# The turned copy of x from the host in a fused attention and expert kernel, with other buffers at its seam and end

## Chip, cores and metric

The kernel runs on one core of one Trainium2 chip. The time is the device's, in microseconds (us), from the start of the program to its end.

## What is computed

The input x has 32 sequences of 256 rows with 128 columns. It is normalised row by row to xn. The output is x + attention(xn) + experts(xn).

```
q, k, v = xn @ Wq.T, xn @ Wk.T, xn @ Wv.T             # 8 heads of 128
g   = -softplus(xn @ Wg.T + bg);  G = cumsum(g)        # per head, over time
lam = softplus(xn @ Wdl.T + Lparam)                    # per head and level of t - s
A   = (q k.T / sqrt(128)) * exp(G_t - G_s) * lam[level(t - s)]     # s <= t
attention = layernorm(A v @ Wo.T + xn) * ln_g + ln_b
xr  = rmsnorm(xn) * rms_w;  scores = softmax(xr @ gate_w.T)         # 8 experts
e   = argmax(scores)
experts = (silu(xr @ W1[e] + b1[e]) @ W2[e] + b2[e]) * max(scores)
```

## The kernel before, in words

Five instruction streams are written by hand, one for each engine: PE (TensorE), ACT (ScalarE), DVE (VectorE), POOL (GpSimd) and SP (the queue of plain transfers). They wait for one another by semaphores, and each runs in the order in which it is written.

**Start.** SP loads small constants, x in four parts of 16 tiles (a tile is 128 rows), the four weight matrices, and further constants. The router (`router`, L567, and `logit_group`, L580) makes the logits of all 64 tiles: PE turns four tiles of raw x with a transpose each, ACT copies them from PSUM (`turned_out`, L836), and PE multiplies them with the centred gate weights, in 16 groups of four. Between the groups stand the preparation of sequence 0: row statistics on DVE (`row_stats`, L1002), the normal rows on ACT (`normal_rows`), a turn of xn to xT_p, products of Wq with Wk and of Wv with Wo (`mn_products`) split in a high and a low half, the products Z of body 0, the decay's log and its scan, and `value_rows`. The last one sends the level values `p2` and the gate parts `pg` to DRAM and back to `val`, in another layout.

**Bodies.** Body b (0 to 31) does the attention of sequence b and prepares sequence b + 1. On PE it is: three argument products (`arguments`, L644), of which ACT makes the exponentials; three rounds of scores `sc`; the products u; the turn of sequence b + 2; Z of b + 1; and the weighing `acc` of u by `att` (L686). DVE multiplies scores and exponentials, takes low halves, makes the output's statistics and normalises it. POOL makes the gate parts, copies rows, and finishes the output (`finish`, L1379), which SP stores. Statistics and normal rows of later tiles are made four tiles per body.

**Sort and sends.** Body 0 to 3 carry the sort of rows by expert on DVE, cut in steps by `yield`; a body calls three. PE's two ranking products (`ranks`, L591) stand in body 0, and ACT copies them. From body 3 on POOL sends five tiles of rows to their slots in DRAM by indirect transfers (`send_rows`), up to body 15.

**Seam.** After body 15 come 72 tiles of experts (`experts`). Their row buffers `xs` and `xf` and the weight copy `w1cur` lie over `expo`, and `hT` and `xfT` over `att`. So SP waits for all weighing of body 15 before it asks for the first rows:

```
sp.wait_ge(av_done, 3 * HALF)
for q in range(NS):
    sp.dma_start(xs[:, q, :], rows_tiles[:, q, :]).then_inc(xs_in[q], 16)
```

**Bodies 16 to 31** have the same attention. POOL fetches the experts' rows of two pairs of tiles per body (`fetch_rows`, L1367) into `got`, and adds them in `finish`: scale by ln_g, add ln_b, add to `base`, scale the fetched rows, add them. At the very end stand `fetch_rows(31)` and `finish(31)`.

## Time and profile before

| | us |
|---|---|
| median of 3 runs (lowest, highest) | 821.13 (819.26, 823.68) |
| profiled execution, its own time | 828.64 |
| its span in the trace | 826.8 |
| PE busy in the span | 774.8 (94%) |
| ACT, DVE, POOL busy | 552.6, 576.4, 401.0 |
| mean granted clock of PE, full speed being 1 | 0.977 |

A stretch of the trace lists how long each engine was busy in it, and PE's granted clock as a share of 2.4 GHz, so 0.50 is 1.2 GHz. A line of the timeline gives start, duration, engine, source line and what is written from what; in square brackets stands how long the engine had idled before, and what ended the wait. One matmul of fp32 shows as two records.

### The profile page before, as it was taken

The page shows a single profiled execution, that of the slowest core. Times are in us where ns is not written, and L with a number is a line of the kernel's source. Part 1 is how long each engine was busy: PE and PEld are TensorE (multiplying, and loading weights), DVE is VectorE, ACT ScalarE, POOL GpSimd, SP SyncE. Part 2 cuts the span into 40 slices and gives each one's busy share as a digit, 9 for nine tenths or more (in the row PEclk, how much of TensorE's full clock was granted, in tenths as well). Part 3 has the DMA queues.
Part 4 walks back from the last instruction along what each step waited for, and adds up shares of the span by engine and source line. Part 5 has one row for each costly group of instructions (what it writes and reads, how often), then busy time and mean ns, then how long its engine had stood idle before and what let it go on. Part 6 is the DMA issues. An engine that isn't in the chain of part 4 may idle for free.

```text
span 826.8 us, 24755 instructions
## 1 busy us (share of the span) xinstructions
PE 774.8 (94%) x7084; PEld 704.3 (85%) x7085; DVE 576.4 (70%) x1373; ACT 552.6 (67%) x1646; POOL 401.0 (48%) x637
## 2 busy tenths in 40 slices
PE   6788999999999999979999999899999999999993
PEld 5777888888888889879989989788999989999983
DVE  5247998887888877745555555676887887787861
ACT  3466778888888887744555555676777777776761
POOL 0022437777766766520000000257677777777775
PEclk9888999999999999989999999999999999999997
DMA  8215453334334422232222222023333333333331
GB/s 264 78 46 124 121 138 115 106 104 113 113 102 121 126 82 77 74 100 60 61 59 60 58 61 58 24 78 100 92 109 96 87 89 95 99 105 95 95 97 38
DMA packets 101593, 76.90 MB, mean 93 GB/s; under 512 B 9400, under 2 KB 91309, under 8 KB 101555
## 3 DMA queue, kind: packets, MB, share of 16 engines
q1 hardware_dynamic: 97459, 67.91, 29.4%
q0 software_dynamic: 4096, 8.53, 3.4%
q8 instruction: 18, 0.29, 0.2%
q14 instruction: 20, 0.16, 0.1%
HBM read 41.54 MB, written 34.86 MB: 92 GB/s over the span
## 4 chain that ended last, share of the span: by engine, by line
PE 71%; DVE 10%; DMA 8%; issue 5%; ACT 4%; SPq 1%; DVEq 1%; POOL 0%; ACTq 0%; POOLq 0%
PE acc L686 13%; PE arg L741 9%; PE misc L545 6%; PE misc L547 6%; PE misc L546 6%; PE arg L658 5%; PE acc L751 5%; PE sc L545 4%; PE sc L547 4%; PE sc L546 4%; PE misc L751 4%; DMA gates_by_part<-pg 4%; DMA val<-gates_by_part 3%; PE acc L587 2%; PE sc L733 1%
## 5 line engine op out<-in xcount | busy, mean ns | idle before, releaser
L880 ACT ACTIVATE expo<-arg,negG 128x128 f32<-128x128 f32 x768 | 209.1, 385 | 60.1 <-PE arg L658 59.2
L686 PE MATMUL acc<-u,att 128*128 128x128 f32 x1536 | 191.8, 279 | 0.0
L686 PEld LDWEIGHTS acc<-u,att 128*128 128x128 f32 x1536 | 181.9, 194 | 0.5 <-issue 0.3
L936 ACT ACTIVATE att<-arg,b1t 128x128 f32<-128x128 f32 x288 | 82.3, 369 | 85.0 <-PE arg L741 85.0
L1088 DVE TENSOR_TENSOR att<-sc,expo 128x512 f32<-128x512 f32 x192 | 123.2, 684 | 11.8 <-ACT expo L880 10.4
L804 ACT CAST z_p<-misc 128x512 fp32r<-128x512 f32 x128 | 75.2, 588 | 51.8 <-PE misc L547 44.9
L1324 POOL COPY xnb<-xn_all 128x256 f32 (+1 forms) x32 | 13.4, 419 | 191.4 <-DMA y_by_slot<-got 173.9
L1041 DVE TENSOR_TENSOR z_p<-misc,z_p 128x512 fp32r<-128x512 f32 x128 | 85.0, 686 | 28.6 <-ACT z_p L804 28.6
L741 PE MATMUL arg<-att,expo 128*128 128x128 f32 x576 | 81.7, 286 | 1.3 <-DVE att L1252 1.3
L658 PEld LDWEIGHTS arg<-val,level 117*128 117x128 f16 x2144 | 65.1, 96 | 20.6 <-issue 19.3
L545 PE MATMUL sc<-z_p,xT_p 128*128 128x512 f32 x192 | 81.7, 426 | 0.3 <-DVE att L1088 0.3
L658 PE MATMUL arg<-val,level 117*128 117x48 f16 (+2 forms) x2144 | 70.9, 186 | 8.7 <-DMA val<-gates_by_part 8.1
L741 PEld LDWEIGHTS arg<-att,expo 128*128 128x128 f32 x576 | 71.6, 195 | 7.1 <-ACT att L936 5.2
L545 PE MATMUL misc<-xT_p,m_p 128*128 128x256 f32 x256 | 76.9, 300 | 0.7 <-DVE z_p L1041 0.7
L547 PE MATMUL sc<-z_p,xT_p 128*128 128x512 f32 x192 | 75.8, 395 | 0.0
L546 PE MATMUL sc<-z_p,xT_p 128*128 128x512 f32 x192 | 75.8, 395 | 0.0
L1376 POOL DMA_INDIRECT got<-y_by_slot,slotst x64 | 65.3, 1020 | 19.9 <-issue 19.7
L1364 POOL DMA_INDIRECT rows_by_slot<-rowst,slotst x64 | 63.9, 999 | 17.6 <-issue 15.8
L546 PE MATMUL misc<-xT_p,m_p 128*128 128x256 f32 x256 | 71.5, 279 | 0.0
L547 PE MATMUL misc<-xT_p,m_p 128*128 128x256 f32 x256 | 71.5, 279 | 0.0
L545 PE MATMUL misc<-n_p,xT_p 128*128 128x512 f32 x128 | 53.6, 419 | 6.3 <-DVE u L1053 6.2
L1248 DVE COPY expo<-wstage 128x512 f32 x72 | 30.8, 427 | 38.4 <-PE arg L741 29.4
(158 smaller groups left out, 1643.8 us busy)
## 6 DMA issues: line engine op xcount, KB each, us to landing
values_by_level<-p SPq DMA_DIRECT2D x32, 435.4 KB
val<-values_by_level SPq DMA_DIRECT2D x32, 435.4 KB
rows_by_slot<-rowst SPq DMA_DIRECT2D x3, 1584.0 KB, 9.1
...
```

Source lines behind the costliest of these rows:

```text
L545: nc.tensor.matmul(dst, lhs(0), rhs(0), start=True, stop=False)
L546: nc.tensor.matmul(dst, lhs(0), rhs(1), start=False, stop=False)
L547: return nc.tensor.matmul(dst, lhs(1), rhs(0), start=False, stop=True)
L658: mm = nc.tensor.matmul(arg[:, half, :, t - at:end - at], level[:, x:x + P], val[:, :, t:end], start=(t == at), stop=True, skip_group_chec ...
L686: mm = nc.tensor.matmul(acc[:, qt, :], att[:, n, h, :], u[:, ks, h * D:(h + 1) * D], start=(h == 0 and n < 2), stop=(h == H - 1 and n != 1))
L741: mm = nc.tensor.matmul(arg_bank[q % 2][:, t * P:(t + 1) * P], w1cur[:, q % 2, t * P:(t + 1) * P], xfT[:, q % 2, :], start=True, stop=True)
L751: mm = nc.tensor.matmul(ybank[q % 2], hT[:, q % 2, t * P:(t + 1) * P], w2[:, bass.ds(e, 1), t, :].rearrange("p a d -> p (a d)"), start=(t ...
L804: nc.scalar.copy(dst, src).then_inc(high_done, 1)
L880: ins = nc.scalar.activation(expo[:, m, h, :].rearrange("p (a c) -> p a c", a=2), arg[:, :, h, :], ACT.Exp, bias=negG[:, k, ks, h:h + 1])
L936: nc.scalar.activation(hT[:, q % 2, t * P:(t + 1) * P], arg_bank[q % 2][:, t * P:(t + 1) * P], ACT.Silu, bias=b1t[:, bass.ds(e, 1), t]).th ...
L1041: nc.vector.tensor_tensor(dst, src, as_f32(hi), ALU.subtract).then_inc(misc_used, 1)
L1088: nc.vector.tensor_tensor(att[:, n, 4 * half:4 * half + 4, :], sc[:, half], expo[:, m, 4 * half:4 * half + 4, :], ALU.mult).then_inc(mult_ ...
```

## The change

The host hands the kernel x a second time, turned (`xT`), and SP loads that in four parts of 2048 columns (`turned_x`): two into the room of w2, two into `wstage` once the weight products are made. The router then is only its products (`router`), 8 groups in the start and 8 in body 0. x itself comes in parts of 4, 12, 24 and 24 tiles, of which only the first stands ahead of the router's columns; the last two, most constants and the columns 2 and 3 are asked for after the first values. Row statistics of 4 tiles are made in the start and of 12 in body 0. The first gate parts go from POOL to DVE, the high halves of all weight products to ACT. The sort starts two calls later, its ranks move to body 1, and sends are six a body from body 4 to 14. `xs`, `xf` and `w1cur` get room of their own, and SP asks for the first rows in body 15. The wait for the experts' outputs moves into body 16. At the end POOL fetches the last rows early into `last`, and DVE adds them (`last_rows`, `last_sum`); ln_b goes into `base` ahead.

```diff
-PREPARE = ["T0", "DL0", "Z0", "Z1", "Z2", "Z3", "T1", "GT", "DL1"]
+PREPARE = ["T0", "DL0", "Z0", "Z1", "T1", "Z2", "Z3", "GT", "DL1"]
...
-FIRST, STEP = 16, 4
+FIRST, STEP, EARLY = 16, 4, 4
...
-SENDS, SENT0 = 5, 3
+SENDS, SENT0 = 6, 4
+SEND_END = SENT0 - (-NT // SENDS)
+X_TILES = ((0, EARLY), (EARLY, FIRST), (FIRST, 40), (40, NT))
...
+last = sb("last", [P, 4, D])
...
-stageT = [aflat[:, 512 * k:512 * k + 512] for k in range(2)]
-xs = eflat[:, 0:NS * XW].rearrange("p (k d) -> p k d", k=NS)
-xf = eflat[:, 528:528 + 2 * D].rearrange("p (k d) -> p k d", k=2)
-w1cur = eflat[:, 1024:1024 + 2 * F].rearrange("p (k f) -> p k f", k=2)
+turned_x = [t[:, 2048 * k:2048 * k + 2048] for t in (w2[:].rearrange("p e f d -> p (e f d)"), wstage[:].rearrange("p a b -> p (a b)"))
+            for k in range(2)]
+xs = sb("xs", [P, NS, XW])
+xf = sb("xf", [P, 2, D])
+w1cur = sb("w1cur", [P, 2, F])
@@ @block.sync
+    def tiles(c):
+        first, end = X_TILES[c]
+        sp.dma_start(xn_all[:, first:end, 0:D], x_dram[:, first:end, :]).then_inc(x_in[c], 16)
+    def columns(c):
+        sp.dma_start(turned_x[c], a["xT"][:, 2048 * c:2048 * c + 2048]).then_inc(xT_in[c], 16)
...
+    tiles(0)
     for dst, name in ((ident[:], "c_ident"), (gate[:, 0:E], "gate"), (rmsw[:], "rmsw")):
...
-    for c in range(1, 4):
-        chunk(c)
...
+    columns(0)
+    sp.dma_start(wstage[:], a["w4"].rearrange("k p d -> p k d")).then_inc(wstage_in, 16)
+    columns(1)
+    sp.dma_start(flat(level), a["c_level"].bitcast(F16)).then_inc(level_in, 16)
+    sp.dma_start(val[GR:KR].rearrange("p h t -> p (h t)"), a["c_causal"].bitcast(F16)).then_inc(level_in, 16)
+    tiles(1)
...
+    def first_rows():
+        for q in range(SENDS):
+            sp.wait_ge(row_out[q], 16 * sent(q))
+        for q in range(NS):
+            sp.dma_start(xs[:, q, :], rows_tiles[:, q, :]).then_inc(xs_in[q], 16)
...
+    sp.wait_ge(const_set, CONSTS)
+    value_rows(0)
+    sp.wait_ge(mn_full, 4)
+    columns(2)
+    columns(3)
+    tiles(2)
...
     load_base(0, 0, False)
     load_base(1, 1, False)
-    sp.wait_ge(const_set, CONSTS)
-    value_rows(0)
+    tiles(3)
...
         value_rows(b + 1)
+        if isinstance(b, int) and b == HALF - 1:
+            first_rows()
         if weights:
-            expert_weights(b - (SENT0 + 1))
+            expert_weights(b - 4)
         elif isinstance(b, int) and b < SENT0:
             zero_rows(b)
         store(b - 1, i - (1 - k), 1 - k, stored_half)
...
-    sp.wait_ge(mn_full, 4)
+    sp.wait_ge(logit_full, NG)
...
-    for q in range(SENDS):
-        sp.wait_ge(row_out[q], 16 * (HALF - SENT0 - (SENDS * (HALF - SENT0) - NT > SENDS - 1 - q)))
-    sp.wait_ge(av_done, 3 * HALF)
-    for q in range(NS):
-        sp.dma_start(xs[:, q, :], rows_tiles[:, q, :]).then_inc(xs_in[q], 16)
     for q in range(NS):
         sp.wait_ge(xf_done, q + 1)
         sp.dma_start(xs[:, q, :], rows_tiles[:, NS + q, :]).then_inc(xs_in[q], 16)
...
-    store(NB - 1, NB // 2 - 1, 1, True)
+    sp.wait_ge(last_step, 2)
+    sp.dma_start(out_dram[:, bass.ds(NB - 2, 2), :], base[:, 1, 2:4, :]).then_inc(base_out[1], 16)
+    sp.wait_ge(last_step, 7)
+    sp.dma_start(out_dram[:, bass.ds(2 * NB - 2, 2), :], base[:, 1, 0:2, :]).then_inc(base_out[1], 16)
+    sp.wait_ge(base_out[1], 16 * NB)
@@ @block.tensor
-    def router(c):
...
-        groups = range(c * NG // 4, (c + 1) * NG // 4)
-        pe.wait_ge(x_in[c], 16)
+    def router(groups):
...
         for j in groups:
+            c, at = divmod(j * GRP * P, 2048)
+            if at == 0:
+                pe.wait_ge(xT_in[c], 16)
             for n in range(GRP):
-                mm = nc.tensor.transpose(arg_bank[j % 2][:, n * P:(n + 1) * P], xn_all[:, j * GRP + n, 0:D], ident[:])
-            mm.then_inc(turned, 1)
-            if j > groups[0]:
-                logit_group(j - 1)
-        logit_group(groups[-1])
...
+                to = (j * GRP + n) * E
+                wide = min(P, NT * E - to)
+                mm = nc.tensor.matmul(acc[:].rearrange("p a d -> p (a d)")[:, to:to + wide],
+                                      turned_x[c][:, at + n * P:at + n * P + P], gate[:, 0:wide],
+                                      start=True, stop=True, skip_group_check=True)
+            mm.then_inc(logit_full, 1)
...
-        if n == 0 and isinstance(b, int) and b == 1:
+        if n == 0 and isinstance(b, int) and b == 2:
             pe.wait_ge(rank_out, 2)
...
+        if seam:
+            pe.wait_ge(yx_done, ST)
         if one:
             r_gt(b, c)
+        if first:
+            router(range(8, 12))
         arguments(b, k, 1, first)
         r_u(b, k, (2, 3))
         scores(b, k, 1, first, (0,))
         scores(b, k, 1, first, (1,))
         arguments(b, k, 2, first)
-        weigh(b, 0, first, first_heads)
+        if first:
+            router(range(12, NG))
+        else:
+            weigh(b, 0, first, first_heads)
         scores(b, k, 2, first)
         if two:
             r_turn(b, "T", b + 2)
+        if first:
+            weigh(b, 0, first, first_heads)
         if one:
             r_z(b, kn, (0, 1))
         if two:
...
         weigh(b, 0, first, last_heads)
...
-        if first:
+        if isinstance(b, int) and b == 1:
             ranks()
...
-        pe.wait_ge(yx_done, ST)
+        pe.wait_ge(xT_done, ST)
+        pe.wait_ge(h_done, FT * ST)
...
     gate_mean()
-    router(0)
+    router(range(0, 2))
+    r_turn(None, "T0", 0)
+    router(range(2, 3))
+    r_logits(None, "DL0", 0, "T0")
+    router(range(3, 4))
     mn_products()
-    r_turn(None, "T0", 0)
+    pe.wait_ge(mn_used, 1)
+    r_z(None, 0, (0, 1))
+    r_turn(None, "T1", 1)
+    router(range(4, 6))
+    pe.wait_ge(mn_used, 2)
+    r_z(None, 0, (2, 3))
+    r_gt(None, 0)
+    router(range(6, 8))
+    r_logits(None, "DL1", 1, "T1")
+    pe.wait_ge(level_in, 32)
     pe.wait_ge(mn_used, 4)
...
     body(0, 0, first=True)
@@ @block.scalar
+    def weights_high():
...
+        for k in range(4):
+            act.wait_ge(mn_full, k + 1)
...
         u_out(b, 1)
+        if first:
+            deviations(1, EARLY, FIRST - EARLY)
         exps(b, k, 1, first)
         if one:
             value_high(c)
+        if first:
+            rms(0, 0, EARLY)
+            rms(1, EARLY, FIRST - EARLY)
+            normal_rows(EARLY, READY - EARLY)
         u_out(b, 3)
         exps(b, k, 2, first)
+        if first:
+            act.wait_ge(logit_full, NG)
+            nc.scalar.copy(logit[:], acc[:].rearrange("p a d -> p (a d)")).then_inc(logit_out, 1)
+            rows(b)
...
-        if first:
+        if isinstance(b, int) and b == 1:
             act.wait_ge(rank_full, 1)
...
-    turned_out(0)
-    deviations(0, 0, FIRST)
...
+    deviations(0, 0, EARLY)
+    act.wait_ge(rstd_done, 1)
...
+    normal_rows(0, EARLY)
     turn(None, "T0", 0)
     act.wait_ge(wlog_in, 32)
...
-    turned_out(1)
-    z_out(None, range(4))
...
-    turned_out(3)
+    weights_high()
+    z_out(None, (0, 1))
+    turn(None, "T1", 1)
+    z_out(None, (2, 3))
     logits(None, "DL1")
...
     body(0, 0, first=True, early=True)
@@ @block.vector
+    def weights_low():
+        for k in range(4):
+            dve.wait_ge(mn_high, k + 1)
...
+    def first_gate_parts():
...
+        dve.wait_ge(scan_done, 1)
+        g, rest = gsum[GP:ZR, :], grest[GP:ZR, :]
+        nc.vector.tensor_scalar(pg[GP:ZR, 0, :], g, 1.0 / G_SCALE, None, ALU.mult).then_inc(gpart_step, 1)
...
+        nc.vector.scalar_tensor_tensor(out=rest, in0=pg[GP:ZR, 0, :], scalar=-G_SCALE, in1=g, op0=ALU.mult,
...
+        nc.vector.tensor_copy(pg[GP:ZR, 1, :], rest).then_inc(gpart_step, 1)
...
+        nc.vector.tensor_tensor(pg[GP:ZR, 2, :], rest, pg[GP:ZR, 1, :], ALU.subtract).then_inc(gpart_step, NGS - 3)
...
+    def last_rows():
...
+        for n, t in ((1, NB - 2), (0, 2 * NB - 2)):
+            for q in range(2):
+                dve.wait_ge(last_in[2 * n + q], 16)
+                part = base[:, 1, 2 * n + q, :]
+                nc.vector.scalar_tensor_tensor(out=part, in0=last[:, 2 * n + q, :], scalar=score[:, t + q:t + q + 1], in1=part,
...
+        dve.wait_ge(last_step, 4)
+        nc.vector.tensor_tensor(base[:, 1, 0:2, :], base[:, 1, 0:2, :], twice(lnb), ALU.add).then_inc(last_step, 1)
+    def last_sum():
+        dve.wait_ge(ln_step, 4 * NB)
+        dve.wait_ge(y_done, NB)
+        nc.vector.tensor_tensor(y[:], y[:], twice(lng), ALU.mult).then_inc(last_step, 1)
+        dve.wait_ge(last_step, 6)
+        nc.vector.tensor_tensor(base[:, 1, 0:2, :], base[:, 1, 0:2, :], y[:], ALU.add).then_inc(last_step, 1)
...
-        if stats:
-            row_stats(b + 1, FIRST + STEP * b, STEP)
+        if first:
+            dve.wait_ge(x_in[1], 16)
+            row_stats(1, EARLY, FIRST - EARLY)
+        elif stats:
+            row_stats(b + 2, FIRST + STEP * b, STEP)
         if not first:
...
             z_out(b, (2, 3))
+        if first:
+            dve.wait_ge(x_in[2], 16)
+            row_stats(b + 2, FIRST + STEP * b, STEP)
+            dve.wait_ge(x_in[3], 16)
         next(sorting, None)
...
+        yield
+        yield
         dve.wait_ge(w_in, W_IN)
...
+        yield
         yield
...
-    row_stats(0, 0, FIRST)
+    row_stats(0, 0, EARLY)
     split_weights()
     turn(None, "T0", 0)
     minus_abs(0)
-    z_out(None, range(4))
     softplus_scan(0)
+    first_gate_parts()
+    parts(0, True)
+    weights_low()
+    z_out(None, (0, 1))
     turn(None, "T1", 1)
-    parts(0, True)
+    z_out(None, (2, 3))
     gates_out(None, 0)
     minus_abs(1)
...
-    body(HALF - 2, 0)
+    body(HALF - 2, 0, sorting=sorting)
...
+    last_rows()
     statistics(NB - 1)
     normalise(NB - 1)
+    last_sum()
@@ @block.gpsimd
+    def fetch_last():
+        for q, t in enumerate((2 * NB - 2, 2 * NB - 1, NB - 2, NB - 1)):
+            nc.gpsimd.indirect_dma_start(out=last[:, q, :], out_offset=None, in_=y_dram,
+                                         in_offset=bass.IndirectOffsetOnAxis(ap=slot[:, t:t + 1], axis=0)).then_inc(last_in[q], 16)
...
+        if first:
+            gate_parts(1)
+            shifts(1, EARLY, FIRST - EARLY)
...
-            shifts(b, FIRST - STEP + STEP * b, STEP)
+            shifts(b + 1, FIRST - STEP + STEP * b, STEP)
...
+                    pool.wait_ge(row_out[q], 16 * sent(q, b))
             gate_parts(b + 1)
         if half:
             fetch_rows(b - 1)
-        elif not isinstance(b, int) or SENT0 <= b < HALF:
+            if isinstance(b, int) and b == NB - 1:
+                fetch_last()
+        elif not isinstance(b, int) or SENT0 <= b < SEND_END:
             send_rows(b)
...
-    shifts(0, 0, FIRST)
+    shifts(0, 0, EARLY)
...
-    gate_parts(0)
+    body(0, 0, 0, False, first=True)
     pool.wait_ge(w_in, W_IN)
-    body(0, 0, 0, False, first=True)
...
-    fetch_rows(NB - 1)
-    finish(NB - 1, NB // 2 - 1, 1, True)
@@ kernel
-"x": g["L0_attn_x"].reshape(NB * T, D),
+"x": g["L0_attn_x"].reshape(NB * T, D), "xT": g["L0_attn_x"].reshape(NB * T, D).T,
```

**PE, the start, up to body 0's preparation.** `acc<-gate` are the router's products, `arg<-ident,xn_all` its transposes, `sc`, `misc` or `arg<-wstage` the weight products, `misc<-ident,xnb` the turn of xn. Before:

```order
L565 MATMUL misc<-gate,ones 128x8
L574 MATMUL arg<-ident,xn_all 128x128 x8
L587 MATMUL acc<-gate,att 128x128 x4
L574 MATMUL arg<-ident,xn_all 128x128 x4
L587 MATMUL acc<-gate,att 128x128 x4
L574 MATMUL arg<-ident,xn_all 128x128 x4
L587 MATMUL acc<-gate,att 128x128 x8
L557 MATMUL sc<-wstage 128x128 x8
L557 MATMUL misc<-wstage 128x128 x8
L611 MATMUL misc<-ident,xnb 128x128 x2
```

Now, where `acc<-gate,w` reads the turned copy in the room of w2:

```order
L592 MATMUL misc<-gate,ones 128x8
L604 MATMUL acc<-gate,w 128x128 x8
L629 MATMUL misc<-ident,xnb 128x128 x2
L604 MATMUL acc<-gate,w 128x128 x4
L572 MATMUL misc<-xT_p,wlog_p 104x256
L573 MATMUL misc<-xT_p,wlog_p 104x256
L574 MATMUL misc<-xT_p,wlog_p 104x256
L604 MATMUL acc<-gate,w 128x128 x4
L584 MATMUL sc<-wstage 128x128 x8
L584 MATMUL arg<-wstage 128x128 x8
```

The transposes are gone, the turn of sequence 0 stands behind two groups, and its log products ahead of the weight products.

**ACT, body 0, from its second exponentials on.** `expo` are exponentials, `xn_all<-xn_all,shift,rstd` normal rows, `lnv`, `lnq` the logs of roots, `z_p` and `xT_p` high halves. Before:

```order
L880 ACTIVATE expo<-arg,negG 128x128 x8
L867 CAST p<-lnlam 72x6x43
L887 COPY u<-misc 128x512
L880 ACTIVATE expo<-arg,negG 128x128 x8
L804 CAST xT_p<-misc 128x256
L804 CAST z_p<-misc 128x512 x2
L849 ACTIVATE zz<-misc,zbias 104x256
L804 CAST z_p<-misc 128x512 x2
```

Now:

```order
L915 ACTIVATE expo<-arg,negG 128x128 x8
L902 CAST p<-lnlam 72x6x43
L849 ACTIVATE lnq<-msq,consts 128x4
L851 ACTIVATE xn_all<-lnq 128x4
L849 ACTIVATE lnq<-msq,consts 128x12
L851 ACTIVATE xn_all<-lnq 128x12
L857 ACTIVATE xn_all<-xn_all,shift,rstd 128x128 x4
L922 COPY u<-misc 128x512
L915 ACTIVATE expo<-arg,negG 128x128 x8
L956 COPY logit<-acc 128x512
L857 ACTIVATE xn_all<-xn_all,shift,rstd 128x128 x4
L836 CAST xT_p<-misc 128x256
```

Roots, eight normal rows and the logits' copy stand between the exponentials and ahead of the turn; the roots of 12 tiles (`lnv`, `rstd`) stand just ahead of the first row shown.

**The end: POOL before, DVE now.** `got` are the experts' rows, `base` the sum that is stored. Before, POOL's last rows are:

```order
L1371 COPY slotst<-slot 128x2
L1372 COPY slotst<-slot 128x2
L1328 TENSOR_TENSOR idle<-idle 1x1
L1376 DMA got<-y_by_slot,slotst 128x128 x4
L1383 TENSOR_TENSOR y<-y,lng 128x256
L1385 TENSOR_TENSOR y<-y,lnb 128x256
L1388 TENSOR_TENSOR base<-base,y 128x256
L1394 TENSOR_TENSOR got<-got,score 128x256 x2
L1399 TENSOR_TENSOR base<-base,got 128x256 x2
```

Now DVE's last rows are these; four sums `base<-last,score,base` stand ahead of them, and POOL ends with `finish` of body 30:

```order
L1177 TENSOR_TENSOR base<-base,lnb 128x256
L1153 TENSOR_TENSOR o<-acc,xn_all 128x256
L1156 BN_STATS ostats<-o 128x6 x2
L1143 TENSOR_TENSOR odif<-ostats 128x2
L1144 TENSOR_TENSOR osum<-ostats 128x4
L1146 TENSOR_TENSOR odif<-odif 128x2
L1147 TENSOR_SCALAR omean<-osum 128x2
L1149 SCALAR_TENSOR_TENSOR odev<-odif,osum 128x2
L1164 TENSOR_SCALAR y<-o,omean,orstd 128x128
L1165 TENSOR_SCALAR y<-o,omean,orstd 128x128
L1182 TENSOR_TENSOR y<-y,lng 128x256
L1184 TENSOR_TENSOR base<-base,y 128x256
```

The sum of body 31 moved from POOL's five operations to DVE, of which two stand behind the normalisation.

## Rows read from the trace of the kernel before

**Rows 1.** Stretches: span, busy us of PE, PEld, DVE, ACT, POOL; PEclk; DMA share; GB/s

```profile
52.00:75.00 23.00, 18.45 (x151) 15.82 (x152) 16.62 (x33) 14.26 (x41) 3.64 (x6) 0.80 0.30 82
...
165.50:184.20 18.70, 18.15 (x177) 16.28 (x177) 15.53 (x38) 15.44 (x47) 13.03 (x23) 1.00 0.38 110
```

**Rows 2.** Timeline of the start: start us, us, engine, line, operation, [idle before <-releaser]

```profile
2.31 0.89 SPq L409 DMA_DIRECT2D xn_all<-in_x  x1
...
8.32 3.19 DVE L1009 BATCH_NORM_STATS2 lnst<-xn_all 128x6 f32<-128x128 f32 x16 [1.98 <-DMA xn_all<-in_x]
...
10.19 2.08 PE L587 MATMUL acc<-gate,att 128*128 128x128 f32 x8
...
17.69 1.63 ACT L825 ACTIVATE xn_all<-xn_all,shift,rstd 128x128 f32<-128x128 f32 x4
...
39.06 1.16 PE L587 MATMUL acc<-gate,att 128*128 128x128 f32 x8 [1.19 <-ACT att L841]
...
44.16 1.03 DVE L1073 TENSOR_TENSOR p<-lnlam,p 72x258 f16<-72x258 f32 x1 [4.26 <-ACT p L867]
...
50.18 0.47 ACT L849 ACTIVATE zz<-misc,zbias 104x256 f32<-104x256 f32 x1 [1.58 <-PE misc L547]
...
52.69 0.69 DVE L1066 TENSOR_TENSOR_SCAN gsum<-ones,zz 8x256 f32<-8x256 f32 x1
...
53.77 1.03 PE L658 MATMUL arg<-val,level 117*128 117x48 f16 x23 [3.62 <-DMA val<-gates_by_part]
```

**Rows 3.** Timeline of bodies 0 to 4, all engines

```profile
54.83 2.18 ACT L880 ACTIVATE expo<-arg,negG 128x128 f32<-128x128 f32 x8 [1.19 <-PE arg L658]
...
70.50 1.28 DVE L1041 TENSOR_TENSOR z_p<-misc,z_p 128x512 fp32r<-128x512 f32 x2
...
73.16 0.61 PE L595 MATMUL arg<-onehot,before 128*128 128x512 bf16 x1 [2.79 <-DVE onehot L1181]
...
73.99 6.18 PE L686 MATMUL acc<-u,att 128*128 128x128 f32 x32
...
80.01 0.75 PE L658 MATMUL arg<-val,level 117*128 117x48 f16 x23
...
82.28 0.69 DVE L1053 COPY u<-misc 128x512 f32<-128x512 f32 x1
...
99.57 0.75 PE L658 MATMUL arg<-val,level 117*128 117x48 f16 x23 [0.73 <-DMA val<-gates_by_part]
...
156.91 0.75 PE L658 MATMUL arg<-val,level 117*128 117x48 f16 x23
```

**Rows 4.** Timeline of POOL in a settled body

```profile
205.00 0.96 POOL L1364 DMA_INDIRECT rows_by_slot<-rowst,slotst  x1 [0.30 <-issue]
...
211.65 0.68 POOL L1328 TENSOR_TENSOR idle<-idle 1x1 f32<-1x1 f32 x1 [2.87 <-ACT rstd L812]
```

**Rows 5.** Timeline of the seam between body 15, the experts and body 16

```profile
357.47 3.73 PE L686 MATMUL acc<-u,att 128*128 128x128 f32 x32
...
362.61 1.77 SPq L512 DMA_DIRECT2D expo<-rows_by_slot  x4
...
364.65 0.60 DVE L1242 TENSOR_SCALAR expo<-expo 128x128 f32<-128x128 f32 x2 [4.42 <-DMA expo<-rows_by_slot]
...
366.75 2.07 PE L741 MATMUL arg<-att,expo 128*128 128x128 f32 x8 [1.11 <-DVE att L1252]
...
382.67 1.14 PE L741 MATMUL arg<-att,expo 128*128 128x128 f32 x8
...
528.07 0.75 PE L658 MATMUL arg<-val,level 117*128 117x48 f16 x23 [0.49 <-DVE got L1259]
```

**Rows 6.** Timeline of the end

```profile
812.99 0.42 DVE L1103 TENSOR_TENSOR o<-acc,xn_all 128x256 f32<-128x256 f32 x1 [3.34 <-PE acc L686]
...
815.60 0.34 DVE L1115 TENSOR_SCALAR y<-o,omean,orstd 128x128 f32<-128x128 f32 x1
...
821.41 0.47 SPq L455 DMA_DIRECT2D out<-base  x1
```

132 lines of the change are left out of this document (51 added, 81 removed).

## Prediction

> **What bounds the kernel now.** I read the stage table first, then the timeline of the start, of the first bodies, of POOL, of the seam around the experts, and of the end. The stage table says where nothing can be had and where something can: in the settled loop PE is busy 18.15 of 18.70 us at granted clock 1.00, while from 52 to 75 us it is busy 18.45 of 23.00 at a mean clock of 0.80, a mix of 1.2 and 2.4 GHz [rows 1]. So the loop is PE's, and the edit hardly touches its matmuls. It touches three edges. At the start PE reaches the first argument matmul of body 0 only at 53.77, after a transfer of the first values [rows 2]. At the seam PE ends body 15 at 361.20 and begins the experts' hidden layer at 366.75, since DVE waited 4.42 us for rows that SP asked for at 362.61 [rows 5]. At the end DVE is done at 815.94, and the last store is issued at 821.41 after five POOL operations [rows 6].
>
> **The start.** Removed: 64 transposes, 16 ACT copies, and three quarters of x as a load ahead of the values. Half of the router's logits (8 of 16 groups) stay ahead of body 0. The new chain, step by step:
> - DVE is through with the gate at 6.3 as before, then 4 rows instead of 16: the 16 took 3.19 [rows 2], so 0.8, and 0.8 for the five short operations behind them: 8.0. Deviation, shift: 1.0 more; four normal rows 1.63 [rows 2], two of them 0.8; POOL's copy 0.4: rows ready to turn at 10.4.
> - PE has two router groups ahead of that turn. They need the first MB of turned x, issued at about 3.6 behind six smaller loads. A MB of x issued at 2.31 was there at 8.32, so 6.0 [rows 2]: 9.7. One group took 2.08 at 10.19 and 1.16 at 39.06 [rows 2]; PE comes from idleness, so I take 2.08: 13.8. Turn, ACT's high and DVE's low half 1.2, with a third group beside them to 16.0, the log products 0.7: 16.7.
> - From ACT's bias step to the end of the scan it took 50.18 to 53.38, 3.2 [rows 2]: 19.9. Gate parts are now four DVE operations. No row of before shows them there; they cost over nothing and under 2.8, four at the scan's 0.69 [rows 2]. I take 1.6, four at the 0.42 of a DVE sum over 256 columns [rows 6], to which they are nearest: 21.5. Value parts 1.03 [rows 2]: 22.5.
> - From the end of these parts (45.19) to the first argument matmul (53.77) it took 8.58, almost all two transfers after one another [rows 2]: body 0 starts at **31.1**. Some 5.5 MB stand ahead in SP's queue; at 1 MB in 3 us they are through at about 22, so they just don't add.
> - A second chain runs beside it: ACT's high halves of the weight products stand behind its value step (20.8 to 23.2), DVE's four low halves behind its value parts (to 25.3), then Z, the second turn, Z, the log products of body 1: **31.4**. The later counts, against 53.77: −22.4. Bounds: 26.8 if the groups run at 1.0 and the turned x comes sooner; 37 if the transfers collide and the products run at half speed. By the Trainium skill (DMA: Bandwidth & Descriptors, Anatomy of one DMA) a transfer costs about 2.0 us and its bytes at 436 GB/s. That would put the first MB 4.4 us behind its issue, and the start 1.6 us earlier than I count. The row with 6.0 decides for me, since more loads are on their way now than then.
>
> **Body 0.** ACT sets its end: before, it ran nearly without a gap from 54.83 on, and DVE's last low half of Z ended at 71.78, 18.0 after the start [rows 3]. ACT now gets in between: deviations of 12 rows 0.53, two roots 1.1, eight normal rows 3.26, the logit copy 0.58, so 5.5. Its first exponentials start some 0.8 later behind the start, and the second wait 1.4 for the four router groups that PE has ahead of their arguments. 7.7, so Z ends at 31.4 + 25.6 = 57.0 against 71.78: −14.8. (Bounds 5.5 and 12, the latter if the groups cost 2.08.) From there to DVE's first u copy of body 1 it was 10.5, with 2.79 of PE's wait for the one-hot rows and two rank copies in it [rows 3]. Now twice four rows of statistics 4.3, the first sort step 1.4, scan 1.2, statistics of the output 2.6: 9.5. **−15.8** when body 1 is under way.
>
> What SP now asks for behind the first values (2.1 MB of turned x, 3.1 MB of x, constants and base rows, 5.8 MB in all) keeps the queue until about 49, and body 1's value transfers, asked for at 43, stand behind it. With 3.5 us each for the two they end at 56. PE wants them at 57.8, so this is hidden, with a cover of 2 us; beyond it the lateness counts in full.
>
> **Bodies 1 to 4** took 76.9 together, 80.01 to 156.91, where four settled ones take 75 [rows 1, 3]. Sort and ranks now fall into them: the rank copies of ACT (1.2) and their two matmuls move from body 0 to body 1, and DVE's sort steps fall two calls later, so bodies 1 to 3 hold the matching of ranks that 0 to 2 held. +1.8; bounds −1 and +5.
>
> **Sends.** Six in a body instead of five cost POOL 1.26 more, 0.96 and 0.30 of issue. It then idled 2.87 for ACT's deviations [rows 4], which hides it; its store stands behind SP's value transfers. Without that cover it would be 11 times that, 14 us. I count nothing. The zeroing of rows is four transfers of three quarters the size: same bytes, nothing.
>
> **Seam.** SP asks for the first rows right after body 16's value transfers, at about 358.3, and not at 362.61; they land 2.0 later, and DVE is free of the scores at 360.3. So rows are scaled at 360.6 to 361.2, and with the weight copy and the turned rows as before the hidden layer starts at 362.7: −4.05. PE then has waited about 1.5 us instead of 5.5. After the long wait its first eight records took 2.07, later ones 1.14 [rows 5]; if the clock stays up, some 2.5 us more are saved on the first three such groups. I count half, −1.2 (bounds 0 and −2.7). The way out is worth nothing: PE's wait of 0.49 for DVE [rows 5] goes, but ACT's table load ends later than that. One sort step now falls into body 14, which also makes the scores: +1.0 (bounds 0 and 1.5).
>
> **End.** DVE does the last sum itself: two operations on 256 columns at 0.42 [rows 6] from 815.94, 0.1 for the turns, so one store is issued at 817.0 and none after it, against 821.41: **−4.4**. The four row sums ahead need the last gathers. POOL issues these before it finishes body 30, at about 807; they land by 810, DVE adds until 811.9, and body 31's statistics begin at 812.99 [rows 6]. That cover is 1.1 us; beyond it each us of delay counts in full. POOL's finish of body 30 moves back by 5.1, its store to 812, still ahead.
>
> Sum: −14.0 up to body 4, −5.2 and +1.0 at the seam, −4.4 at the end: **−22.6**. The profiled execution took 828.64 (span 826.8), so 806.0; against the median of the runs shown, 821.13, that is **798.5**.
>
> **Rivals.**
> 1. The start is shorter: groups at 1.0, turned x 1.6 sooner, and the groups in body 0 hide behind ACT: start at 27, body 0 +5.5. Another −6.6: 792. For it: the groups at 39.06 [rows 2]. Against: PE begins from idleness.
> 2. The early bodies give more back. DVE enters body 1 behind its own queue (statistics of 12 and 4 rows, a sort step), PE stalls at the third u product, and 6 to 8 us of the gain go: 805. For it: 82.28 for the first u copy [rows 3], where PE was already waiting. Against: it then waited for the one-hot rows too, which is gone.
> 3. The start gains nothing: the third and fourth MB of turned x, asked for only after the first values, hold PE in the middle of body 0 until it has lost what it won. Only seam and end stay: −8.6, 812.5, and with the early bodies 817 or so.
> 4. The other side: PE's clock. After its wait for the first values PE ran body 0 at a mean of 0.80, and the 32 records after the wait for ranks took 6.18 against 3.73 at the seam [rows 1, 3, 5]. The edit takes PE's filling work out of the start and puts more waits into it. Each us of work at 1.2 GHz that ran at 2.4 adds one us, and a body holds 18 us of it. If bodies 0 and 1 ran wholly low, 36 us less the 5 that are lost already: 829.5, slower. It decides from 22.6 us of such work on. Against it: in the rows before, the clock came back within body 0, and the wait for ranks goes. The Trainium skill (TensorE: Matmul & The Clock Gate, HAM oscillation) says that a kernel whose matmuls wait for data again and again falls back to the low clock each time. Here that would be this rival.
>
> **How the numbers follow.** Forecast (794 to 803): 0.50. Rival 1 (785 to 794): 0.20. Rival 2 (803 to 811): 0.20. Rival 3: 0.06. Rival 4: 0.04. 788 to 808 leaves out the lower part of rival 1, the upper of rival 2, and rivals 3 and 4: about 2 in 10. A measurement of this kernel tells about 0.5% (4 us) from no change. Faster by more than that: the first three and most of rival 3, 0.94; within it 0.03; slower 0.03.
>
> **What would show it.** Right: the first argument matmul at 29 to 34 and not 53.77; Z of body 0 done at 54 to 60; PE at the first hidden layer within 2 us of body 15's last product; the last store issued about 1.1 us after DVE's normalisation; loop bodies still 18.7. Wrong: body 1 or 2 over 23 us (rival 2), PE waiting in body 0 for turned x (rival 3), a granted clock under 0.7 over the first two bodies (rival 4), or loop bodies over 19 us, which would mean that the sixth send is not hidden.

## The result, and the profile after

The changed kernel took **791.95 us** (median of 4 runs, 790.44 to 794.01) against 821.16 of the kernel before (4 runs, 819.26 to 823.68): ratio 0.9612, 95% interval 0.9575 to 0.965, 29.2 us less. The forecast was 798.5 and 22.6 less. In the same kernel's second set of runs (below) the ratio was 0.9625. The profiled execution took 790.44, span 788.6. Before's had 826.8, so the spans differ by 38.2: before's profile lay 7.5 above its own median, the one after 1.5 below.

The start of the changed kernel, timeline (start, duration, engine, line, operation, idle before):

```profile
8.68 3.67 PE L604 MATMUL acc<-gate,w 128*128 128x128 f32 x16 [2.54 <-DMA w<-in_xT]
...
12.40 1.06 PE L604 MATMUL acc<-gate,w 128*128 128x128 f32 x8
...
16.60 0.69 DVE L1116 TENSOR_TENSOR_SCAN gsum<-ones,zz 8x256 f32<-8x256 f32 x1
...
17.32 0.29 DVE L1079 TENSOR_SCALAR pg<-gsum 8x256 f16<-8x256 f32 x1
...
18.95 1.03 DVE L1123 TENSOR_TENSOR p<-lnlam,p 72x258 f16<-72x258 f32 x1
...
28.55 0.74 PE L676 MATMUL arg<-val,level 117*128 117x48 f16 x23 [0.61 <-DMA val<-gates_by_part]
```

PE gets the first MB of turned x 5.0 us behind its issue (3.70), does two router groups in 3.67 and the third in 1.06, and the first argument matmul comes at 28.55, against 53.77 [rows 2]. SP's queue (SPq) behind the first values, same kernel:

```profile
27.68 9.37 SPq L499 DMA_DIRECT2D kP<-in_c_kP  x1
...
43.07 0.71 SPq L418 DMA_DIRECT2D xn_all<-in_x  x1
...
43.83 3.27 SPq L482 DMA_DIRECT2D values_by_level<-p  x1
...
47.15 2.64 SPq L484 DMA_DIRECT2D gates_by_part<-pg  x1
...
53.52 0.31 SPq L488 DMA_DIRECT2D val<-values_by_level  x1
...
53.87 0.79 SPq L490 DMA_DIRECT2D val<-gates_by_part  x1
```

One issue of a small constant (L499) holds SP for 9.37 us, with 3.5 MB (the second half of turned x and 1.5 MB of x) just issued ahead of it; most issues elsewhere take 0.3 to 0.5. Body 1's values (L482) are asked for at 43.83, as soon as the last 1.5 MB of x is, and are back only at 57.5. What PE and DVE do meanwhile:

```profile
50.88 3.73 PE L704 MATMUL acc<-u,att 128*128 128x128 f32 x32
...
52.41 0.86 DVE L1047 BATCH_NORM_STATS2 lnst<-xn_all 128x6 f32<-128x128 f32 x4
...
57.60 0.76 PE L676 MATMUL arg<-val,level 117*128 117x48 f16 x23 [2.99 <-DMA val<-gates_by_part]
...
61.12 0.69 DVE L1103 COPY u<-misc 128x512 f32<-128x512 f32 x1
```

PE is through with body 0 at 54.61 and waits 2.99 for the values. DVE is done with Z of body 0 and goes on at 52.41, and begins the first u copy of body 1 at 61.12, against 71.78 and 82.28 [rows 3]. The seam:

```profile
336.69 3.73 PE L704 MATMUL acc<-u,att 128*128 128x128 f32 x32
...
337.53 1.78 SPq L477 DMA_DIRECT2D xs<-rows_by_slot  x4
...
340.54 0.48 DVE L1324 TENSOR_SCALAR xf<-xs 128x128 f32<-128x128 f32 x2 [1.10 <-DMA xs<-rows_by_slot]
...
340.97 0.43 PE L760 MATMUL sc<-ident,xf 128*128 128x128 f32 x2 [0.55 <-DVE xf L1324]
...
342.43 1.16 PE L768 MATMUL arg<-att,w1cur 128*128 128x128 f32 x8 [1.02 <-DVE att L1334]
```

The hidden layer starts 2.0 us behind body 15's last product (340.42), at full clock, against 5.55 and 2.07 for the first group [rows 5]. The end:

```profile
785.06 0.34 DVE L1165 TENSOR_SCALAR y<-o,omean,orstd 128x128 f32<-128x128 f32 x1
...
785.51 0.43 DVE L1182 TENSOR_TENSOR y<-y,lng 128x256 f32<-128x256 f32 x1
...
785.97 0.42 DVE L1184 TENSOR_TENSOR base<-base,y 128x256 f32<-128x256 f32 x1
...
786.42 0.37 SPq L564 DMA_DIRECT2D out<-base  x1
```

The last issue ends at 786.79, the span at 788.6, 1.8 later. Before, the last issue ended at 821.88 [rows 6] and the span 4.9 later.

Where the time went, by PE's first argument matmul of a body. The second pair are two later profiles, of a kernel that runs like the one before (own_buffers_alone) and of the changed kernel (changed_again), both within 0.6 us of their own medians:

| less, us, up to | predicted | first pair | second pair |
|---|---|---|---|
| body 0 | 22.4 | 25.2 (53.77, 28.55) | 24.9 (54.09, 29.19) |
| body 5 | 14.0 | 21.5 (156.91, 135.42) | 18.2 (156.46, 138.30) |
| body 15 | 13.0 | 20.3 (342.18, 321.88) | 16.7 (340.88, 324.20) |
| body 16 | 18.2 | 30.2 (528.07, 497.86) | 25.6 (526.31, 500.72) |
| body 31 | 18.2 | 30.5 (798.45, 767.92) | 24.4 (796.88, 772.46) |
| the end | 22.6 | 38.2 | 32.0 |

### The profile page after: what moved, and what is told of

It is laid out like the page before. It is cut to its first block, busy times and chain, and to the rows that moved or that the text cites. A ratio compares the mean times of both kernels' runs of the same rounds, so it can differ in the third digit from the quotient of the medians.

```text
span 788.6 us, 24497 instructions
## 1 busy us (share of the span) xinstructions
PE 753.8 (96%) x7019; PEld 685.9 (87%) x7021; DVE 579.1 (73%) x1387; ACT 545.5 (69%) x1636; POOL 393.1 (50%) x621
## 4 chain that ended last, share of the span: by engine, by line
PE 70%; DVE 11%; DMA 6%; issue 4%; SPq 4%; ACT 3%; DVEq 1%; ACTq 0%
PE acc L704 14%; PE arg L768 9%; PE misc L572 6%; PE misc L574 6%; PE misc L573 6%; PE arg L676 5%; PE sc L572 5%; PE acc L778 4%; PE sc L574 4%; PE sc L573 4%; DMA gates_by_part<-pg 4%; PE misc L778 3%; DMA val<-gates_by_part 2%; SPq L499 1%; DVE att L1138 1%
## 5 line engine op out<-in xcount | busy, mean ns | idle before, releaser
L704 PE MATMUL acc<-u,att 128*128 128x128 f32 x1536 | 189.3, 276 | 0.0
L704 PEld LDWEIGHTS acc<-u,att 128*128 128x128 f32 x1536 | 179.3, 192 | 0.3
L1409 POOL COPY xnb<-xn_all 128x256 f32 (+1 forms) x32 | 15.1, 472 | 188.1 <-PE misc L574 169.4
L768 PE MATMUL arg<-att,w1cur 128*128 128x128 f32 x576 | 80.0, 282 | 1.3 <-DVE att L1334 1.2
L676 PEld LDWEIGHTS arg<-val,level 117*128 117x128 f16 x2144 | 64.8, 96 | 18.8 <-issue 14.2
L768 PEld LDWEIGHTS arg<-att,w1cur 128*128 128x128 f32 x576 | 69.7, 191 | 7.5 <-ACT att L981 3.9
L1461 POOL DMA_INDIRECT got<-y_by_slot,slotst x60 | 61.7, 1028 | 18.9 <-issue 18.9
L1330 DVE COPY w1cur<-wstage 128x512 f32 x72 | 30.8, 428 | 37.2 <-PE arg L768 28.3
```

The lines of the kernel that those rows point to most:

```text
L676: mm = nc.tensor.matmul(arg[:, half, :, t - at:end - at], level[:, x:x + P], val[:, :, t:end], start=(t == at), stop=True, skip_group_chec ...
L704: mm = nc.tensor.matmul(acc[:, qt, :], att[:, n, h, :], u[:, ks, h * D:(h + 1) * D], start=(h == 0 and n < 2), stop=(h == H - 1 and n != 1))
L768: mm = nc.tensor.matmul(arg_bank[q % 2][:, t * P:(t + 1) * P], w1cur[:, q % 2, t * P:(t + 1) * P], xfT[:, q % 2, :], start=True, stop=True)
```

## The experiments

Nine kernels were timed against the kernel before on the same chip. Three more (end_two_stores, end_pool_op and bodies_written_out) ran once each, for their profile, and only distances inside that profile are used.

| kernel | median, us | ratio to before (95%) |
|---|---|---|
| tail_alone | 819.37 | 0.9917 (0.9885 to 0.9949) |
| seam_alone | 818.95 | 0.9929 (0.99 to 0.9959) |
| own_buffers_alone | 826.82 | 1.0012 (0.9983 to 1.0041) |
| queue_shorter | 793.75 | 0.9625 (0.9595 to 0.9654) |
| changed_again | 794.48 | 0.9625 (0.9593 to 0.9657) |
| queue_and_stats | 794.3 | 0.963 (0.9599 to 0.9661) |
| queue_stats_rows | 791.96 | 0.9593 (0.9561 to 0.9625) |
| router_ahead | 800.48 | 0.9702 (0.967 to 0.9734) |
| filled_wait | 792.53 | 0.9593 (0.956 to 0.9626) |

### The end

**tail_alone** is the kernel before with `last`, `fetch_last`, `last_rows`, `last_sum` and SP's two last stores, as in the diff of the change.

> The kernel before with the new end alone. Theory A (only the POOL operations after the normalisation go): one store about 1.0 us after DVE's normalisation, 4.4 us less, about 816.7 as a median, ratio 0.9946. Theory B (the 7.7 us by which the ends of the two profiles differ are all the edit's; 3.1 of them lie behind the issue of the last store, 4.92 against 1.81): 813.5, ratio 0.9907, and 1.8 us from the end of the last issue to the end of the span. By A that stretch has no part in it and the 4.92 was one execution's.

Theory B: 0.83% of 825.2 are 6.8 us, nearer to its 7.7. Theory A's 4.4 lie just inside the interval's edge, so the trace decides. The last issue ended at 816.31, the span at 818.1: 1.8 us and not 4.9, so 3.1 us more go behind the last store. Two further kernels ask what these are.

**end_two_stores**

```diff
-            sp.wait_ge(last_step, 2)
-            sp.dma_start(out_dram[:, bass.ds(NB - 2, 2), :], base[:, 1, 2:4, :]).then_inc(base_out[1], 16)
             sp.wait_ge(last_step, 7)
             sp.dma_start(out_dram[:, bass.ds(2 * NB - 2, 2), :], base[:, 1, 0:2, :]).then_inc(base_out[1], 16)
+            sp.dma_start(out_dram[:, bass.ds(NB - 2, 2), :], base[:, 1, 2:4, :]).then_inc(base_out[1], 16)
```

> The changed kernel with both last stores issued behind the last sum, as the kernel before has them. After the end of the last issue the span goes on for 4.9 us in three kernels with the old end and for 1.8 in three with the new one. Theory A (the second store makes the difference): 4.9 again, the span 3.5 us longer than with one. Theory B (POOL's own end: its last instruction ended 5.9 us ahead of the end of the span in all kernels with the old end): 1.8, and the span longer by the second issue alone, 0.45.

The last two stores of this kernel; its span is 794.2:

```profile
791.48 0.37 SPq L562 DMA_DIRECT2D out<-base  x1
...
791.90 0.47 SPq L563 DMA_DIRECT2D out<-base  x1
```

It is 1.83 us from the end of the last issue (792.37) to the end of the span: theory B, the second store is not the cause.

**end_pool_op**

```diff
             body(NB - 1, NB // 2 - 1, 1, True, more=False)
+            pool.wait_ge(last_step, 7)
+            carry_wait()
```

> The changed kernel with one 1x1 addition on POOL that waits for the last sum. Theory B (the program ends a fixed time behind POOL's last instruction): the addition ends some 0.3 us behind DVE's sum and the span 5.9 us behind that, so 4 us longer than in the changed kernel, and 5.8 from the end of the last issue's start on, though the stores are the same. Theory A (the second store): nothing changes, 1.8 us behind the last issue.

The end of this kernel; its span is 798.4:

```profile
792.19 0.37 SPq L564 DMA_DIRECT2D out<-base  x1
...
792.24 0.18 POOL L1413 TENSOR_TENSOR idle<-idle 1x1 f32<-1x1 f32 x1 [6.43 <-DVE base L1184]
```

One 0.18 us addition on POOL, while SP issues the very same store, brings back 4 us: the span ends 5.98 behind POOL (792.42) and 5.84 behind the issue. Theory B. With the old end POOL's last addition ended 5.9 us ahead of the span's end too (820.91 of 826.8 in the kernel before). So in these kernels the program ends 1.8 us behind SP's last issue or 5.9 behind POOL's last operation, whichever is later, and the edit took POOL out of that.

### The seam

**seam_alone** is the kernel before with own `xs`, `xf`, `w1cur`, `first_rows` and the moved wait of PE; **own_buffers_alone** has only the buffers:

```diff
-        xs = eflat[:, 0:NS * XW].rearrange("p (k d) -> p k d", k=NS)
-        xf = eflat[:, 528:528 + 2 * D].rearrange("p (k d) -> p k d", k=2)
-        w1cur = eflat[:, 1024:1024 + 2 * F].rearrange("p (k f) -> p k f", k=2)
+        xs = sb("xs", [P, NS, XW])
+        xf = sb("xf", [P, 2, D])
+        w1cur = sb("w1cur", [P, 2, F])
```

> The kernel before with the new seam alone (own buffers, SP's early rows, the moved wait of PE; still five rows in a send). Theory A (the wait and the low clock behind it): hidden layer about 2.0 us behind body 15's last product and not 5.5, and 2.5 us from the first groups at full clock: 6.0 less, about 815, ratio 0.993. Theory B (the experts' loop itself runs faster with buffers of its own, 2.12 against 2.17 us per tile in the two profiles): 9.9 less, about 811.3, ratio 0.988.

> The kernel before with xs, xf and w1cur in buffers of their own and nothing else; SP still asks for the first rows when body 15 is through. Theory A (the wait and the clock): hidden layer still 5.5 us behind the last product, groups at 2.07 first, no change, 821. Theory B (the place of the buffers sets the loop's pace): 3.4 less, 817.7, with 2.12 us per tile.

By the medians theory A in both: 5.9 us less, and nothing. The profile of seam_alone shows one half of it. From body 15's first arguments to body 16's it takes 181.3 against 185.4 in own_buffers_alone, 4.1 less: the hidden layer starts 2.42 behind body 15's product and not 5.39, and body 16's arguments come 0.99 behind the start of the last projection and not 1.65. The clock behind the wait was low here too (columns as in rows 1):

```profile
361.63:365.00 3.37, 3.37 (x17) 3.37 (x18) 1.78 (x6) 1.14 (x4) 0.00 (x0) 0.56 0.51 141
```

Between hidden layer and last projection it takes 158.8 (before 159.7), and the changed kernel 154.4. The clock accounts for a part of that, in the first tiles. But the changed kernel's loop of four tiles is faster in every later pass too, though the instructions are the same. PE in own_buffers_alone, the turn of a tile's rows (L733) at the start of two passes, and the projection (L751) between:

```profile
429.35 0.32 PE L733 MATMUL sc<-ident,xf 128*128 128x128 f32 x1
...
430.93 1.00 PEld L751 LDWEIGHTS acc<-w,att 128*128 128x128 f32 x8 [0.29 <-issue]
...
438.27 0.33 PE L733 MATMUL sc<-ident,xf 128*128 128x128 f32 x1
```

A pass takes 8.92, and the first weight load of one projection a pass waits 0.29 for nothing but issue. What sets the faster kernels apart for PE is new code ahead of this loop, so the loop lies in another place.

**bodies_written_out** (the kernel before, PE only)

```diff
-            body(1, 1)
-            with pe.Fori(1, HALF // 2) as i:
+            for b in range(1, 4):
+                body(b, b % 2)
+            with pe.Fori(2, HALF // 2) as i:
```

> The kernel before with bodies 2 and 3 of PE written out, as the changed kernel has them, and nothing else: PE's instructions are the same, only the place of its later code moves. In the experts' loop four tiles (one pass) take 8.90 to 8.93 us in four kernels with the old start, and 8.69 to 8.73 in two with the new one; the difference sits at one projection, whose first weight load waits 0.26 for issue in the slower ones. Theory A (the place of the code): the pass changes, to about 8.7. Theory B (something else of the new start or of the sends): it stays at 8.9.

The same rows of this kernel:

```profile
425.96 0.33 PE L733 MATMUL sc<-ident,expo 128*128 128x128 f32 x1
...
427.37 0.99 PEld L751 LDWEIGHTS acc<-w,att 128*128 128x128 f32 x8
...
434.69 0.32 PE L733 MATMUL sc<-ident,expo 128*128 128x128 f32 x1
```

8.73 a pass, and the wait is gone: theory A. Over the whole loop the changed kernel's faster passes make 2.8 to 3.1 us (worked out below), of which no step of the prediction knew. By the Trainium skill (Runtime: NRT & Kernel Launch, Instruction fetch mechanics) a taken branch to code outside an engine's window of prefetched instructions stalls it. This run agrees so far as moving the code alone took the wait away; that the wait was a fetch, no run here shows.

### The start

**queue_shorter**

```diff
             load_base(1, 1, False)
-            tiles(3)
...
             value_rows(1)
+            tiles(3)
...
-                    dve.wait_ge(x_in[3], 16)
+                if isinstance(b, int) and b == 3:
+                    dve.wait_ge(x_in[3], 16)
```

> The changed kernel with the last quarter of x asked for behind body 1's first value transfers (DVE's wait for it moved to the end of body 3). Theory A (SP's full queue holds body 1's values): 1.5 MB less ahead of them, the values land by about 51, the first argument matmul of body 1 moves from 57.6 to 54.6 and the time falls by 3.0, to about 789, ratio 0.961. Rival (DVE is late next): the argument matmul comes at 54.6 too, but DVE's first u copy stays near 61, PE waits for it at the third u product, and the time stays within 1 us of the changed kernel's 792.

The rival. SP's issue of the values takes 0.40 here and not 3.27, and body 1's argument matmul stands right behind body 0's last product, at 55.48. So the queue did hold it. Then, in this kernel:

```profile
55.48 0.75 PE L676 MATMUL arg<-val,level 117*128 117x48 f16 x23
...
62.12 0.68 DVE L1103 COPY u<-misc 128x512 f32<-128x512 f32 x1
...
62.87 0.80 PE L572 MATMUL misc<-n_p,xT_p 128*128 128x512 f32 x1 [2.88 <-DVE u L1103]
```

PE waits 2.88 for DVE's first u copy, which comes 8.68 behind Z of body 0 as before (8.71). Stretches of this kernel (columns as in rows 1) show what followed:

```profile
55.40:60.00 4.60, 4.58 (x62) 3.74 (x60) 4.40 (x12) 4.17 (x14) 3.85 (x9) 1.00 1.13 288
60.00:65.00 5.00, 2.13 (x5) 1.77 (x6) 4.79 (x18) 2.73 (x11) 1.53 (x3) 0.71 0.51 114
65.00:70.00 5.00, 5.00 (x39) 3.93 (x38) 3.80 (x6) 2.46 (x8) 2.06 (x3) 0.60 0.00 0
70.00:75.00 5.00, 5.00 (x40) 4.70 (x39) 3.36 (x7) 3.31 (x10) 0.40 (x1) 1.00 0.39 95
```

PE's clock fell to 0.71 and 0.60, and body 2 began 24.2 us behind body 1, not 18.8 as in the first profile.

**queue_and_stats** and **queue_stats_rows** go on from there, with **changed_again** beside them:

```diff
-                elif stats:
+                elif stats and not (isinstance(b, int) and b == 1):
                     row_stats(b + 2, FIRST + STEP * b, STEP)
...
                     normalise(b - 1)
+                if isinstance(b, int) and b == 1:
+                    row_stats(b + 2, FIRST + STEP * b, STEP)
```

and, in the second of them, in SP's body 15:

```diff
-                value_rows(b + 1)
                 if isinstance(b, int) and b == HALF - 1:
                     first_rows()
+                value_rows(b + 1)
```

> The changed kernel as it is, as the measure for the three beside it on the same chip: ratio 0.961 as before, within 0.957 to 0.965; body 1's first argument matmul 29 us behind that of body 0.

> The shorter queue again, and besides DVE takes the statistics of body 1's four rows (3.0 us) behind the first products of body 1 and not at its head. Theory A (two waits stood one behind the other: SP's queue, then DVE's own): the first u copy of body 1 comes about 3 us earlier, PE waits under 0.5 us for it and its clock stays at 1.00; body 2 starts 44.9 to 46 us behind body 0, not 47.9, and the time falls by 2 to 3 us under the changed kernel's on the same chip, ratio about 0.958. Rival (DVE's work of body 1 only moves): the wait turns up later in body 1 or in body 2, and the time stays within 1 us.

> As the one before, and SP asks for the experts' first rows ahead of body 16's value transfers and not behind them. DVE waited 1.1 us for these rows in the changed kernel, so the hidden layer starts 0.9 to 1.1 us earlier behind body 15: 1.0 us under the kernel beside it, ratio about 0.957. Rival: body 16's values or the stores behind them come later and cost as much: nothing.

Against 794.48 the first took 794.3: the rival again. Body 1's arguments came at 54.07, and body 2's came 49.1 us behind body 0's, not 49.9. PE waited 1.27 for the u copy, and 1.84 later in the body for DVE's products. DVE's work of the early bodies only moves; in body 2 it was busy 19.4 of 20.2 us. But theory A's clock of 1.00 was missed too. A stretch of body 1 and the whole of it in this kernel:

```profile
66.00:70.00 4.00, 3.73 (x14) 3.18 (x15) 3.21 (x6) 0.37 (x1) 0.40 (x1) 0.61 0.25 61
...
54.07:77.63 23.56, 20.45 (x181) 17.99 (x179) 20.11 (x46) 16.60 (x50) 8.49 (x17) 0.93 0.61 155
```

PE was busy for 20.45 us in body 1, against 18.51 at a clock of 1.00 in the first profile of the changed kernel. So of the time won ahead of body 1, about 3 us went into waits for DVE and 2 into the low clock. The second kernel took 791.96. Its hidden layer starts 0.55 behind body 15 and not 2.1, 1.5 us less and more than expected; the intervals overlap, so this rests on the trace.

**router_ahead**

```diff
+            sp.wait_ge(mn_full, 4)
+            columns(2)
+            columns(3)
             value_rows(0)
...
-            router(range(6, 8))
+            router(range(6, NG))
...
-                if first:
-                    router(range(8, 12))
...
-                if first:
-                    router(range(12, NG))
```

> The changed kernel with the second half of the router ahead of body 0 again: SP asks for the third and fourth MB of turned x ahead of the first values, and PE does groups 8 to 15 before body 0. Theory A (the half inside body 0 saves what PE does there): body 0 starts 6 to 9 us later, at 35 to 37, and PE has 7.4 us less to do in it, but ACT and DVE have as much as before and set its end: 4 to 6 us longer in all, ratio 0.967. Rival (body 0 is PE's, and body 1's values come late anyway): body 0 gets shorter by all of it and the time stays within 1.5 us.

6.0 us more than changed_again in the medians: theory A. The two profiles differ by 3.6 (spans 796.8 and 793.2). PE works without a gap from 28.5 on and starts body 0 at 35.68, 6.5 later. Body 0 takes 24.77 against 29.23. Then body 1 takes 22.99 against 20.63, with 2.89 of PE's wait for the u copy. So body 2 begins 4.4 later. PE's mean clock, 0.93 in both bodies against 0.97 and 0.87, has a part in these numbers. Having half the router inside body 0 is worth 3.6 us by the profiles and 6.0 by the medians.

**filled_wait** has twelve products ahead of body 1's arguments, which overwrite them, and asks for the experts' first rows ahead of body 16's values, as above:

```diff
+                if isinstance(b, int) and b == 1:
+                    pe.wait_ge(exp_done, 3)
+                    for _ in range(12):
+                        nc.tensor.matmul(arg_bank[0], n_p[:, 0, 0:P], n_p[:, 0, 0:512], start=True, stop=True)
                 arguments(b, k, 0, first)
```

> The changed kernel with two edits far apart: PE does twelve 128x128x512 products of the kernel's weights into the argument bank (2.8 us at full clock, overwritten by the arguments) while it waits for body 1's first values, and SP asks for the experts' first rows ahead of body 16's values. Theory A (in body 1 the clock that falls in this wait costs, where it falls): body 1 runs at granted clock 1.00 and takes 18.8 to 19.3 us as in the first profile of the changed kernel, where it stayed up, and not 20.6 as in the second, where it fell to 0.50; the hidden layer starts 0.6 us and not 2.1 behind body 15. About 1 us less on average for the first and 1.5 for the second: ratio 0.959. Rival (DVE is the bound of body 1 whatever PE's clock): body 1 takes 20 us or more at full clock, and only the seam gains: ratio 0.961.

Theory A. Stretches of the wait and behind it, first in changed_again, whose PE idled 3.71 there:

```profile
54.70:58.40 3.70, 0.01 (x1) 0.00 (x0) 3.50 (x11) 1.51 (x4) 3.27 (x8) 0.79 0.78 223
58.40:62.00 3.60, 3.58 (x29) 3.03 (x30) 2.70 (x11) 2.49 (x10) 1.86 (x3) 0.50 1.03 236
62.00:66.00 4.00, 4.00 (x36) 3.29 (x35) 2.13 (x5) 1.91 (x8) 0.00 (x0) 0.79 0.00 0
66.00:70.00 4.00, 4.00 (x42) 3.38 (x41) 3.93 (x8) 4.00 (x14) 2.33 (x3) 1.00 0.00 0
```

then in filled_wait, whose PE did products from 56.05 to 59.03 and waited 1.03:

```profile
54.70:58.40 3.70, 3.70 (x25) 3.32 (x24) 3.46 (x12) 2.04 (x6) 1.91 (x5) 1.00 0.30 66
58.40:62.00 3.60, 2.57 (x32) 1.91 (x31) 3.46 (x12) 1.15 (x5) 3.22 (x5) 1.00 1.14 308
62.00:66.00 4.00, 4.00 (x40) 3.35 (x39) 3.46 (x13) 3.81 (x15) 0.05 (x2) 1.00 0.37 81
66.00:70.00 4.00, 4.00 (x42) 3.38 (x41) 3.93 (x7) 4.00 (x13) 2.29 (x3) 1.00 0.01 4
```

The clock stays at 1.00, and body 1 takes 18.58 against 20.63. One profile each would be little, since in the first profile of the changed kernel the clock stayed up without filling. But end_two_stores and end_pool_op have the same start unfilled: PE waited 3.95 and 4.15 there, its clock was 0.50 behind the wait, and body 1 took 20.76 and 21.66. So of four unfilled profiles three fell. At the seam:

```profile
326.85 1.75 SPq L477 DMA_DIRECT2D xs<-rows_by_slot  x4
...
340.31 3.73 PE L704 MATMUL acc<-u,att 128*128 128x128 f32 x32
...
342.98 0.38 DVE L1328 TENSOR_SCALAR xf<-xs 128x128 f32<-128x128 f32 x2
...
344.59 1.16 PE L772 MATMUL arg<-att,w1cur 128*128 128x128 f32 x8 [0.33 <-DVE att L1338]
```

DVE no longer waits for the rows, and the hidden layer starts 0.55 behind the last product (344.04). At 0.9593 this kernel and queue_stats_rows are the lowest of all; neither is told apart from the changed kernel by its interval.

## Why the prediction came out as it did

- **Direction and place were right; the sum was too small**, by 6.6 us in the medians. Rival 1's 792 is the measured median, but by luck: its 6.6 us were all to come from the start and body 0. The profiles show 4.2 to 7.5 more than forecast there, up to body 5, and some 6 us more from two terms that neither it nor the forecast had.
- **Start, body 0 at 31.1: 28.55.** The chain ran in the order given, and rival 1's first half came true. "I take 2.08" for a group held for neither: 1.84 for the first two, 1.06 for the third on. Turned x took 5.0 and not 6.0. By the Trainium skill (DMA: Bandwidth & Descriptors, Anatomy of one DMA), whose fit is for transfers that POOL issues, an estimate is 4.4; the row of this transfer, which SP issued, lies between. Gate parts 1.6 (17.32 to 18.92) and the 8.6 from the parts to the matmul came as taken.
- **Body 0, +7.7: +5.9** (28.55 to 52.41 for Z, 23.9, against 18.0). DVE's way to body 1's u copy, 9.5: 8.7. So DVE came to that copy 21.2 and not 15.8 earlier.
- **"Hidden, with a cover of 2 us" failed.** PE was free at 54.61, not at 57.8, and the values came at 57.5, not at 56: 3.0 to 3.7 us of PE's wait, which put body 1 at 57.60. That this is near the predicted 57.8 is luck. The values were 1.5 to 2.4 late in the two profiles, as SP was held at its issues; the larger part of the lost cover is that PE was free 3.1 to 3.2 sooner, by the shorter start. Nor did the lateness "count in full": without it DVE's own queue (rival 2's mechanism) and PE's clock take its place, as queue_shorter and queue_and_stats show.
- **Bodies 1 to 4, +1.8: +0.9** (57.60 to 135.42, 77.8 against 76.9) in the first pair, +2.3 (79.9 against 77.6) in the second, where the clock fell in body 1.
- **Rival 4** was no fall of 36 us, but its mechanism is there: 2 us of body 1 in changed_again, undone by filled_wait, and 2 in queue_and_stats. In the first profile the clock stayed at 1.00 over a wait of 2.99, in queue_shorter it fell after one of 2.88. What decides that stays open.
- **Sends, 0: near.** POOL's wait for ACT's deviations went from 2.9 to 1.4 a body, so the 14 us did not come. Bodies 5 to 14 took 186.5 against 185.3, and 185.9 against 184.4 in the second pair. Of these 1.2 and 1.5 the sort step in body 14 is 0.5 and 0.1 (predicted: +1.0); what makes the rest, no run shows.
- **Seam, −4.05 and −1.2 by the clock: −3.5 and −2.4 in the first pair, −3.3 and −1.7 in the second.** The second number is put down to the clock: from the hidden layer's start to the turn of rows at 378.16 PE took 11.4 us (10.7 in the second pair), the first 3.25 of them at 0.50, and now takes 9.0 at 1.00, with hidden groups of 1.16 from the first on. Counting half was too little. The way out, "worth nothing", held, and for the reason given: PE's arguments come 0.65 earlier, but ACT's first exponentials follow them after 1.47 and not 1.00, as its table load ends 0.59 behind their start and not 0.12, so 0.2 is left.
- **The loop's passes: a term that was missing.** From that turn of rows to the last projection the loop took 148.3 us and takes 145.5 (148.5 and 145.4 in the second pair): −2.8 and −3.1, which bodies_written_out gives to the place of the code. Of the 9.9 by which the seam shrank in the first pair, this is the part that no step had.
- **End, −4.4: −7.6.** The last store came 1.02 behind the normalisation, as worked out. The step that failed is "no store after it, so 4.4": it followed the edit to the last store and not to the end of the program, for which POOL counted.

In the second pair, 9.4 us more went than predicted: 3.7 up to body 15, 3.7 at the seam, 3.2 at the end, and 1.2 the other way behind the seam, half of it in body 16. The two terms that no step had are the loop's code place (2.8 to 3.1) and POOL's end (3.1); the start was rival 1's more than the forecast's.
